# Four-layer graph network, two graphs per core: operand loads reordered, masked scores moved to SBUF, roundings on GpSimd, one scaling in four on ScalarE

## The chip, the cores and the metric

The kernel runs on the eight cores of one Trainium2 chip. Each core works alone on two of the sixteen graphs. The time of a run is the device time of the slowest core, in microseconds. The kernel before takes 106.99 us (median of three runs, 106.9 to 107.0).

## The reference

Per graph: 512 nodes with 64 channels, and a dense 512 x 512 matrix `adj` (symmetric in its pattern, not in its values; the diagonal is set). Four blocks follow each other, each with a residual:

- `h = max(layernorm(x), 0)` stands ahead of each block.
- Chebyshev, order 4: `L = I - D adj D` with `D` the inverse square roots of the row sums, and `x += sum_k T_k(L) h W_k + b`.
- Attention, two layers behind a tanh encoder: `q, k, v = tanh(h W + b)`, `att = softmax(q k^T * adj - 9e15 * (1 - adj))` over each row, `att v`; then a three-layer MLP on both layers' outputs, and `x += MLP`.
- Graph convolution with `adj + I` normalised by its row sums, a ReLU, and `x +=` the result.
- Last block: `t = adj h`, and `x += (t > 0.5 ? 1 : t * 0)`.

All inputs and outputs are fp32.

## The kernel before, in words

Every matrix product goes through TensorE. Where the result must be exact to fp32, an operand is held in two parts, a rounded one (`_hi`, type fp32r) and the remainder (`_lo`), and products of the parts are added up in PSUM. The 512 rows of a graph lie in four blocks of 128 partitions (block index `i` or `j`); many steps are done by halves of two blocks (`PARTS`, index `h`).

The order of work is written out by hand for each engine in `ORDER`: a list of step names such as `bias2.1-0` (step `bias2`, attention layer 1, graph 0). `run_steps` issues them in just that order, so each engine is a queue in order, and steps wait for each other through semaphores. The two graphs are interleaved so that one computes while the other waits.

Each graph owns four PSUM banks of 2 KB per partition (`bank`, index 0 to 3). They are used again and again by other steps, so many waits guard a bank. The score blocks use banks 1 and 2 in turn (`score_bank`), the turned (transposed) probabilities banks 3 and 0, the turned blocks of `adj` banks 0 and 1 (`adj_bank`).

Loads: SyncE's queue brings `x` of graph 0 (128 KB), four blocks of `adj` of graph 0 (256 KB each), four of graph 1, and the square weights (800 KB). ScalarE's queue brings `tall` (227.5 KB: the Chebyshev weights, 128 KB of it, then encoder weights, convolution weights and bias columns) and then `x` of graph 1.

Start: VectorE makes the layernorm (`stats`, `join`, `centre`, `norm`, `norm_low`) and combines the Chebyshev weights (`combine_orders`, `split_cheb`); TensorE turns the `adj` blocks (`turn_a`), ScalarE copies each turned block rounded (`copy_a`, `at_hi`), VectorE takes the remainder (`split_a`, `at_lo`). From block 2 on, `turn_a` waits for `split_a` of the block two before it, since the bank is shared. ScalarE also sums the rows (`row_sum`), GpSimd takes the roots and makes the mask's bias (`mask_bias`, tile `gate`). Then come three Chebyshev propagations (`prop0` to `prop2`, line L903, each followed by a `fold`).

Attention, per graph, layer and block i: `scores` (TensorE, PSUM), `mask` (VectorE, L761: scores times adj, in place in PSUM), `bias` (VectorE, L772: adds `gate` and takes the row's extreme, PSUM and SBUF in, `probs` in SBUF out), `exp` (ScalarE, L569), `scale` (VectorE: reciprocal L788 and L790), `turn` (TensorE, L1037), `copy_pt` (ScalarE, L576), `split_probs` (VectorE, L780), and `attend` (TensorE, L1051). Blocks 0 and 1 take the scores from plain fp32 `q_t` and `k_t`; blocks 2 and 3 take three products of parts. The parts are made so: ScalarE applies tanh twice to the same PSUM bank, once into fp32 (`k_t`, `v_n`) and once into the rounded tile (`round_k` L545, `round_v` L563), and GpSimd subtracts (`split_k` L455, `split_q` L459, `split_v` L465). `scores` of block 2 and 3 wait until `bias` has freed the bank two blocks before; `attend` waits for the last `bias` as well, since it writes into the score banks.

Of the kernel before, what the change touches and what calls it, by code (L numbers as in the profile page):

```python
# [30 lines left out]
BUSY = (8,)  # L31
EPS = 1e-5
# [17 lines left out]
        scores0.2-1 scores1.2-1 attend_0.2-0 turn3.2-0 values.2-1 scores2.2-1 turn0.2-1 scores3.2-1  # L50
        attend_1.2-0 mlp1_first_0-0 mlp1_0-0 mlp1_first_1-0 mlp1_1-0 turn1.2-1 mlp2_0-0 turn2.2-1 mlp2_1-0
        mlp3_0-0 turn3.2-1 attend_0.2-1 mlp3_1-0 mlp1_first_0-1 attend_1.2-1 mlp1_0-1 mlp1_first_1-1
# [64 lines left out]
PROPS = 5  # L117
# [98 lines left out]
def graph_layers(nc, x, adj, w_tall, w_square, out, K):  # L216
# [33 lines left out]
    with ExitStack() as ctx:  # L250
# [48 lines left out]
        def adj_bank(g, i):  # L299
            return g.bank[:, i % 2, :]  # L300
# [847 lines left out]
```

## Time and profile before

One profiled execution, page of the slowest core:

| what | us |
|---|---|
| median of three runs, not profiled | 106.99 |
| the profiled execution | 107.79 |
| span of its slowest core, core 3 | 106.0 |
| TensorE (PE) busy | 96.8 |
| VectorE (DVE) busy | 87.4 |
| ScalarE (ACT) busy | 64.6 |
| GpSimd (POOL) busy | 44.5 |

The span runs from the first to the last instruction of the core; 1.79 us of the execution lie around it. The granted TensorE clock is 1.00 on that core, the higher level (2.4 GHz). The chain that ended last is 72% TensorE, 10% a load of `adj`, 8% VectorE.

### The profile page before, as it was taken

How to read it: one execution, taken by the hardware profiler on the slowest of the kernel's cores; microseconds unless marked ns; L12 is line 12 of the kernel's file. 1: busy time of each engine (PE TensorE's matmuls, PEld its weight loads, DVE VectorE, ACT ScalarE, POOL GpSimd, SP SyncE). 2: the span in 40 equal slices, each digit the busy share in tenths (PEclk: the TensorE clock that was granted, in tenths of full speed). 3: DMA queues.
4: the chain of work that ended last, by engine and by line, in shares of the span. 5: the costliest groups of instructions: out<-in, count | busy, mean ns of one | idle time of the engine just before them, and what ended most of it. 6: DMA issues, size and time to landing. Idle time of an engine off the chain costs nothing.

```text
span 106.0 us, 2027 instructions; the slowest of 8 cores (104.3 to 106.0 us)
## 1 busy us (share of the span) xinstructions
PE 96.8 (91%) x648; PEld 81.1 (76%) x648; DVE 87.4 (82%) x326; ACT 64.6 (61%) x153; POOL 44.5 (42%) x77
## 2 busy tenths in 40 slices
PE   4949869999999995999999999999999998999990
PEld 1416669999998972677889598869898987998880
DVE  0399979889787489999999889899998875899932
ACT  3128784862322894999796989799988344211220
POOL 6057960494078568403304081507580060631500
PEclk9999999999999999999999999999999999999999
DMA  2898981000000000000000000000000000000011
GB/s 38 265 237 125 243 313 70 6 0 0 0 0 6 3 3 0 0 0 3 0 0 0 0 6 0 0 0 0 6 0 0 0 0 0 9 0 0 0 50 50
DMA packets 2314, 3.80 MB, mean 36 GB/s; under 512 B 256, under 2 KB 1152, under 8 KB 2304
## 3 DMA queue, kind: packets, MB, share of 16 engines
q1 hardware_dynamic: 1728, 3.18, 11.5%
q10 hardware_dynamic: 576, 0.50, 1.7%
q8 instruction: 5, 0.08, 0.3%
q14 instruction: 5, 0.04, 0.1%
HBM read 3.41 MB, written 0.26 MB: 35 GB/s over the span
## 4 chain that ended last, share of the span: by engine, by line
PE 72%; DMA 10%; DVE 8%; issue 2%; SPq 2%; ACT 2%; POOL 1%; DVEq 0%
PE banks_g L903 19%; PE banks_g L1051 11%; DMA a_nat_g<-adj 10%; PE banks_g L951 8%; PE banks_g L1037 7%; PE banks_g L1014 6%; PE banks_g L995 3%; PE banks_g L864 2%; DVE banks_g L761 2%; PE banks_g L1061 2%; PE banks_g L1065 2%; PE banks_g L987 2%; PE banks_g L980 2%; SPq L364 2%; PE banks_g L1070 1%
## 5 line engine op out<-in xcount | busy, mean ns | idle before, releaser
L389 POOL TENSOR_TENSOR rstd_g<-vareps_g,nhalf 128x2 f32<-128x2 f32 x16 | 11.9, 745 | 24.1 <-DVE vareps_g L650 24.1
L903 PE MATMUL banks_g<-at_hi_g,u_pair_g 128*128 128x256 f32 x80 | 20.7, 294 | 0.0
L903 PE MATMUL banks_g<-at_lo_g,u_pair_g 128*128 128x256 f32 x80 | 19.6, 281 | 0.0
L519 ACT ACTIVATE y_t_g<-banks_g 128x256 f32<-128x256 f32 x20 | 7.7, 384 | 18.4 <-PE banks_g L903 17.6
L903 PEld LDWEIGHTS banks_g<-at_hi_g,u_pair_g 128*128 128x128 f32 x80 | 15.1, 189 | 0.3 <-DVE u_pair_g L682 0.2
L903 PEld LDWEIGHTS banks_g<-at_lo_g,u_pair_g 128*128 128x128 f32 x80 | 15.1, 189 | 0.0
L780 DVE TENSOR_TENSOR pt_lo_g<-banks_g,pt_hi_g 128x512 fp32r<-128x512 f32 x16 | 10.8, 686 | 1.0 <-ACT pt_hi_g L576 1.0
L569 ACT ACTIVATE probs_g<-probs_g,negmax_g 128x512 f32<-128x512 f32 x16 | 11.5, 721 | 0.0
L761 DVE TENSOR_TENSOR banks_g<-banks_g,a_nat_g 128x512 f32<-128x512 f32 x16 | 11.1, 693 | 0.1
L772 DVE CUSTOM_DVE_ANT_0 probs_g<-banks_g,gate_g 128x512 f32<-128x512 f32 x16 | 11.0, 686 | 0.2
L576 ACT ACTIVATE pt_hi_g<-banks_g 128x512 fp32r<-128x512 f32 x16 | 9.6, 599 | 2.5 <-PE banks_g L1037 2.5
L1051 PE MATMUL banks_g<-pt_hi_g,v_hi_g 128*128 128x256 f32 x32 | 10.2, 319 | 0.0
L1037 PE MATMUL banks_g<-ident,probs_g 128*128 128x128 f32 x64 | 9.4, 275 | 0.1
L465 POOL TENSOR_TENSOR v_lo_g<-v_n_g,v_hi_g 128x512 fp32r<-128x512 f32 x4 | 5.4, 1347 | 9.0 <-ACT v_n_g L559 7.6
L1051 PE MATMUL banks_g<-pt_lo_g,v_hi_g 128*128 128x256 f32 x32 | 9.0, 282 | 0.0
L1051 PE MATMUL banks_g<-pt_hi_g,v_lo_g 128*128 128x256 f32 x32 | 9.0, 282 | 0.0
L1037 PEld LDWEIGHTS banks_g<-ident,probs_g 128*128 128x128 f32 x64 | 7.5, 141 | 1.9 <-DVE probs_g L790 0.5
L951 PE MATMUL banks_g<-ident_pair,y_t_g 128*128 128x64 f32 x64 | 8.9, 274 | 0.1
L951 PEld LDWEIGHTS banks_g<-ident_pair,y_t_g 128*128 128x128 f32 x64 | 8.1, 190 | 0.8 <-ACT y_t_g L519 0.8
L459 POOL TENSOR_TENSOR q_lo_g<-q_t_g,q_hi_g 128x256 fp32r<-128x256 f32 x4 | 3.0, 746 | 13.5 <-ACT q_hi_g L541 13.5
L790 DVE TENSOR_SCALAR probs_g<-probs_g,inv_total_g 128x512 f32<-128x512 f32 x16 | 7.8, 487 | 0.6
L850 PE MATMUL banks_g<-ones_row,ones_bf 128*128 128x512 bf16 x24 | 6.8, 444 | 1.4 <-POOL ones_row L377 1.4
(121 smaller groups left out, 251.7 us busy)
## 6 DMA issues: line engine op xcount, KB each, us to landing
a_nat_g<-adj SPq DMA_DIRECT2D x8, 256.0 KB, 9.5
square<-w_square SPq DMA_DIRECT2D x1, 800.0 KB, 12.0
tall<-w_tall ACTq DMA_DIRECT2D x1, 227.5 KB, 3.9
x_in_g<-x SPq DMA_DIRECT2D x1, 128.0 KB, 3.7
x_in_g<-x ACTq DMA_DIRECT2D x1, 128.0 KB, 5.4
out<-x_out_g SPq DMA_DIRECT2D x2, 64.0 KB, 1.6
out<-x_out_g ACTq DMA_DIRECT2D x2, 64.0 KB, 1.6
```

The source lines that it names most:

```text
L389: root = gp.tensor_tensor(g.rstd[:, r], g.vareps[:, r], nhalf[:, 0:ROWS], ALU.pow)
L519: sc.activation(g.y_t[:, cols(h)], y_bank(g, h), ACT.Copy).then_inc(g.y_copied, 1)
L569: sc.activation(g.probs[:, i, :], g.probs[:, i, :], ACT.Exp, bias=g.negmax[:, i:i + 1], scale=-1.0, accum_out=g.total[:, i:i + 1]).then_in ...
L576: sc.activation(g.pt_hi[:, :, block_cols(i)], turn_bank(g, a, i).rearrange("p (j n) -> p j n", n=P), ACT.Copy)\
L761: ve.tensor_tensor(score_bank(g, i), score_bank(g, i), g.a_nat[:, i, :], ALU.mult)\
L772: ve.tensor_tensor_reduce(g.probs[:, i, :], score_bank(g, i), g.gate[:, i, :], -1.0, 3.0e38, ALU.add, ALU.min, g.negmax[:, i:i + 1]).then_ ...
L780: ve.tensor_tensor(g.pt_lo[:, :, block_cols(i)], turn_bank(g, a, i).rearrange("p (j n) -> p j n", n=P), g.pt_hi[:, :, block_cols(i)].bitca ...
L790: ve.tensor_scalar(g.probs[:, i, :], g.probs[:, i, :], g.inv_total[:, i:i + 1], None, ALU.mult)\
L903: mm = te.matmul(y_bank(g, h), g.u_pair[:, j, :, :].rearrange("p a c -> p (a c)"), at[:, j, cols(h)], start=(j == 0 and at is g.at_hi), st ...
L951: mm = te.matmul(to[:, i, :], g.y_t[:, block_cols(h * ROWS + i)], by, start=not cheb, stop=True, skip_group_check=cheb)
L1037: mm = te.transpose(turn_bank(g, a, i)[:, block_cols(j)], g.probs[:, i, block_cols(j)], ident[:])
L1051: mm = te.matmul(pv_bank(g, h), v[:, block_cols(j)], pt[:, j, cols(h)], start=(j == 0 and n == 0), stop=(j == RB - 1 and n == 2))
```

## The change

- Loads: `x` of graph 1 goes from ScalarE's queue to SyncE's, behind the four blocks of `adj` of graph 0. `tall` is cut in two transfers: the Chebyshev columns (128 KB) stay first on ScalarE's queue, the rest (99.5 KB) goes to SyncE's queue behind all of `adj`; who needs the rest waits for `narrow_in`.
- Blocks 2 and 3 of graph 0's `adj` are turned into banks 2 and 3 of graph 1, so they wait for no `split_a`; graph 1's first `ht_cheb` steps wait until those banks are read.
[...]
- `round_k` and `round_v` go from a second tanh on ScalarE to a copy on GpSimd (128 x 512, fp32 to fp32r), followed by the same subtraction.
- `mask` writes into `probs` (SBUF) instead of back into PSUM, and `bias` reads `probs` and `gate`, both in SBUF. `scores` and `attend` wait for `mask` only.
- The scaling of block 3 (`ACT_SCALES = (3,)`) is an activation on ScalarE; VectorE keeps its reciprocal.
- Propagation 0's first half is cut in two steps by column half (`propagate_early`), each waiting only for the blocks it reads.
- All five orders are rewritten.

```diff
-            return g.bank[:, i % 2, :]
+            return graphs[-1].bank[:, i, :] if g.n == 0 and i >= 2 else g.bank[:, i % 2, :]
 ...
             for g in graphs:
-                if g.n == 0:
-                    sp.dma_start(g.x_in[:], x[g.n]).then_inc(g.x_loaded, 16)
+                sp.dma_start(g.x_in[:], x[g.n]).then_inc(g.x_loaded, 16)
                 for i in range(RB):
                     sp.dma_start(g.a_nat[:, i, :], adj[g.n][:, i, :]).then_inc(g.a_loaded[i], 16)
+            sp.dma_start(tall[:, K * C:], w_tall[:, K * C:]).then_inc(narrow_in, 16)
 ...
-            act.dma_start(tall[:], w_tall).then_inc(tall_in, 16)
-            for g in graphs[1:]:
-                act.dma_start(g.x_in[:], x[g.n]).then_inc(g.x_loaded, 16)
+            act.dma_start(tall[:, 0:K * C], w_tall[:, 0:K * C]).then_inc(tall_in, 16)
 ...
+            def combine_orders(_):          # on GpSimd
+                pool.wait_ge(tall_in, 16)
+                c = [cheb_ws[:, k, :] for k in range(K)]
+                gp.tensor_tensor(c[0], c[0], c[1], ALU.add).then_inc(orders_done, 1)
+                gp.tensor_tensor(high_orders[:], c[2], c[3], ALU.add).then_inc(orders_done, 1)
+                gp.tensor_scalar(order_parts[:, 0, :], c[2], -4.0, None, ALU.mult).then_inc(orders_done, 1)
 ...
+            def round_k(g, a):
+                pool.wait_ge(g.k_done, a + 1)
+                gp.tensor_copy(g.k_hi[:], g.k_t[:]).then_inc(g.k_high, 1)
 ...
+            def round_v(g, a):
+                pool.wait_ge(g.v_done, a + 1)
+                gp.tensor_copy(g.v_hi[:], g.v_n[:]).then_inc(g.v_high, 1)
 ...
+            def scale_probs(i):             # on ScalarE, i = 3
+                def f(g, a):
+                    act.wait_ge(g.inv_done, 4 * a + i + 1)
+                    sc.activation(g.probs[:, i, :], g.probs[:, i, :], ACT.Copy, scale=g.inv_total[:, i:i + 1])\
+                        .then_inc(g.act_scaled, 1)
 ...
-                    ve.tensor_tensor(score_bank(g, i), score_bank(g, i), g.a_nat[:, i, :], ALU.mult)\
+                    ve.tensor_tensor(g.probs[:, i, :], score_bank(g, i), g.a_nat[:, i, :], ALU.mult)\
                         .then_inc(g.masked, 1)
 ...
-                    ve.tensor_tensor_reduce(g.probs[:, i, :], score_bank(g, i), g.gate[:, i, :], -1.0, 3.0e38,
+                    ve.tensor_tensor_reduce(g.probs[:, i, :], g.probs[:, i, :], g.gate[:, i, :], -1.0, 3.0e38,
                                             ALU.add, ALU.min, g.negmax[:, i:i + 1]).then_inc(g.biased, 1)
 ...
+            def propagate_early(g, h):
+                wait_operand(g, 0, 0)
+                pe.wait_ge(g.a_low, ROWS * (h + 1))
+                add_product(g, 0, h, range(ROWS))
 ...
                     if i >= 2:
-                        pe.wait_ge(g.biased, 4 * a + i - 1)
+                        pe.wait_ge(g.masked, 4 * a + i - 1)
```

Of the new orders, the stretches that the prediction speaks of:

```
tensor:  ... turn_a3-0 cheb_weights_0-0 ht_cheb_1-0 turn_a0-1 cheb_weights_1-0 turn_a1-1
         prop0_first_1-0 prop0_first_0-0 prop0_0-0 prop0_1-0 ht_cheb_0-1 fold0_0-0 ...
         values.1-0 scores0.1-0 ht_enc_0-1 ht_enc_1-1 scores1.1-0 encode_0-1 encode_1-1 scores2.1-0
         scores3.1-0 keys_0.1-1 queries_0.1-1 keys_1.1-1 queries_1.1-1 turn0.1-0 values.1-1 turn1.1-0 ...
vector:  ... norm_cheb_1-0 split_a0-0 split_a1-0 split_cheb-0 stats_cheb_0-1 norm_low_cheb_1-0 ...
         norm_low_enc_0-1 norm_low_enc_1-1 mask0.1-0 bias0.1-0 mask1.1-0 bias1.1-0 mask2.1-0 mask3.1-0
         scale0.1-0 scale1.1-0 bias2.1-0 bias3.1-0 split_probs0.1-0 ...
gpsimd:  ... root_enc_0-1 root_enc_1-1 round_k.1-0 split_k.1-0 split_q.1-0 mask_bias2-0 add_mlp_bias-0
         mask_bias2-1 round_v.1-0 mask_bias3-0 round_k.1-1 split_v.1-0 more_roots-1 split_q.1-1
         split_k.1-1 round_v.1-1 split_v.1-1 mask_bias3-1 round_k.2-0 split_q.2-0 split_k.2-0 ...
```

## Rows read from the trace of the kernel before

**Rows 1.** Windows of core 3: from:to, length, busy PE, PEld, DVE, ACT, POOL, clock, DMA, GB/s.

```profile
0.00:14.20 14.20, 9.96 (x51) 5.42 (x51) 9.56 (x52) 7.19 (x17) 8.62 (x21) 1.00 0.81 194
39.80:47.50 7.70, 6.26 (x30) 4.22 (x29) 7.51 (x17) 6.19 (x17) 3.57 (x4) 1.00 0.00 0
47.50:80.00 32.50, 32.50 (x204) 27.00 (x204) 30.90 (x78) 28.74 (x69) 13.09 (x15) 1.00 0.01 1
41.50:81.00 39.50, 39.07 (x237) 31.79 (x237) 37.68 (x95) 35.39 (x85) 15.00 (x17) 1.00 0.00 1
```

**Rows 2.** The chain that ended last, core 3: start, length, what.

```profile
3.04 11.12 DMA a_nat_g<-adj
...
40.80 0.82 DVE h_pair_g L682
...
47.48 0.66 PE banks_g L1037 x4
...
86.65 0.45 PE banks_g L1065 x2
```

**Rows 3.** Timeline of core 3, VectorE and GpSimd: start, length, instruction.

```profile
5.49 1.29 POOL L389 TENSOR_TENSOR rstd_g<-vareps_g,nhalf 128x2 f32<-128x2 f32 x1 [2.72 <-DVE vareps_g L650]
...
21.78 0.74 POOL L407 TENSOR_TENSOR x_b_g<-x_in_g,square 128x256 f32<-128x256 f32 x1
22.04 0.63 DVE L742 TENSOR_TENSOR u_pair_g<-u_g,u_pair_g 128x128 fp32r<-128x128 f32 x1
...
23.45 0.29 DVE L742 TENSOR_TENSOR u_pair_g<-u_g,u_pair_g 128x128 fp32r<-128x128 f32 x1
...
39.46 1.26 POOL L455 TENSOR_TENSOR k_lo_g<-k_t_g,k_hi_g 128x512 fp32r<-128x512 f32 x1 [0.41 <-ACT k_hi_g L545]
39.50 2.11 DVE L682 TENSOR_TENSOR h_pair_g<-h_nat_g,h_pair_g 128x128 fp32r<-128x128 f32 x2
40.69 0.77 POOL L459 TENSOR_TENSOR q_lo_g<-q_t_g,q_hi_g 128x256 fp32r<-128x256 f32 x1
...
49.99 1.27 POOL L455 TENSOR_TENSOR k_lo_g<-k_t_g,k_hi_g 128x512 fp32r<-128x512 f32 x1
50.35 0.68 DVE L772 CUSTOM_DVE_ANT_0 probs_g<-banks_g,gate_g 128x512 f32<-128x512 f32 x1
```

**Rows 4.** Timeline of core 5, the same VectorE step.

```profile
38.44 1.56 DVE L682 TENSOR_TENSOR h_pair_g<-h_nat_g,h_pair_g 128x128 fp32r<-128x128 f32 x2
```

**Rows 5.** Groups by form, core 3: shapes, count, busy us, mean ns, idle before.

```profile
L465 POOL TENSOR_TENSOR v_lo_g<-v_n_g,v_hi_g 128x512 fp32r<-128x512 f32 x4 | 5.4, 1347 | 9.0 <-ACT v_n_g L559 7.6 <-ACT v_hi_g L563 1.4
L455 POOL TENSOR_TENSOR k_lo_g<-k_t_g,k_hi_g 128x512 fp32r<-128x512 f32 x4 | 5.1, 1276 | 0.4 <-ACT k_hi_g L545 0.4
L459 POOL TENSOR_TENSOR q_lo_g<-q_t_g,q_hi_g 128x256 fp32r<-128x256 f32 x4 | 3.0, 746 | 13.5 <-ACT q_hi_g L541 13.5
L469 POOL TENSOR_TENSOR x1b_g<-x_g,square 128x256 f32<-128x256 f32 x2 | 1.5, 740 | 0.0
L448 POOL TENSOR_SCALAR gate_g<-a_nat_g 128x512 f32<-128x512 f32 x1 | 0.6, 617 | 0.1
...
L772 DVE CUSTOM_DVE_ANT_0 probs_g<-banks_g,gate_g 128x512 f32<-128x512 f32 x16 | 11.0, 686 | 0.2
...
L438 POOL TENSOR_TENSOR ident_pair<-ident 128x64 f32<-128x64 f32 x1 | 0.3, 320 | 0.0
L431 POOL CAST enc_hi<-tall 128x128 fp32r<-128x128 f32 x1 | 0.3, 289 | 0.0
```

**Rows 6.** Spans of cores, their granted clock.

```profile
core 3: 106.0 us, clock 1.000
...
core 5: 104.3 us, clock 0.998
```

**Rows 7.** The page's DMA issues: count, KB each, median us to landing.

```profile
tall<-w_tall ACTq DMA_DIRECT2D x1, 227.5 KB, 3.9
```

**Rows 8.** One line, L790: min/median/max ns, first and last start.

```profile
L790 DVE TENSOR_SCALAR probs_g<-probs_g,inv_total_g x16: 485/486/489, 45.1 to 80.1; 128x512 f32<-128x512 f32 x16
```

More of the change, by code:

```diff
@@ new lines @@
+    "gpsimd": """
+        prepare_identities-0 root_cheb_0-0 root_cheb_1-0 combine_orders-0 roots_0-0 mask_bias0-0 roots_1-0
+        mask_bias1-0 root_cheb_0-1 root_cheb_1-1 roots_0-1 mask_bias0-1 roots_1-1 more_roots-0
+        add_cheb_bias-1 add_cheb_bias-0 mask_bias1-1 prepare_enc-0 root_enc_0-0 root_enc_1-0 root_enc_0-1
+        root_enc_1-1 round_k.1-0 split_k.1-0 split_q.1-0 mask_bias2-0 add_mlp_bias-0 mask_bias2-1
+        round_v.1-0 mask_bias3-0 round_k.1-1 split_v.1-0 more_roots-1 split_q.1-1 split_k.1-1 round_v.1-1
+        split_v.1-1 mask_bias3-1 round_k.2-0 split_q.2-0 split_k.2-0 round_v.2-0 split_v.2-0 split_q.2-1
+        round_k.2-1 split_k.2-1 round_v.2-1 add_mlp_bias-1 split_v.2-1 root_gcn_0-0 scale_gcn_0-0
+        root_gcn_1-0 scale_gcn_1-0 root_gcn_0-1 scale_gcn_0-1 root_gcn_1-1 scale_gcn_1-1 root_last_0-0
+        root_last_1-0 root_last_0-1 root_last_1-1""".split(),
@@ L476, in _ @@
                 "add_mlp_bias": add_mlp_bias, **{f"mask_bias{i}": mask_bias(i) for i in range(RB)},
-                "prepare_identities": prepare_identities, "prepare_enc": prepare_enc,
-                **layer(0, split_q=split_q, split_k=split_k, split_v=split_v),
-                **layer(1, split_q=split_q, split_k=split_k, split_v=split_v),
-            }, graphs, once=("prepare_identities", "prepare_enc"))
+                "prepare_identities": prepare_identities, "combine_orders": combine_orders, "prepare_enc": prepare_enc,
+                **layer(0, split_q=split_q, split_k=split_k, split_v=split_v, round_k=round_k, round_v=round_v),
+                **layer(1, split_q=split_q, split_k=split_k, split_v=split_v, round_k=round_k, round_v=round_v),
+            }, graphs, once=("prepare_identities", "prepare_enc", "combine_orders"))
         @block.scalar
@@ L542, in round_q @@
                     .then_inc(g.q_done, 1)
-            def round_k(g, a):
-                sc.activation(g.k_hi[:], k_bank(g, a), ACT.Tanh, bias=k_bs[a]).then_inc(g.k_done, 1)
             def lay_bias(g, a):
@@ L838, in _ @@
                           last_end=last_end, add_last=add_last),
-                **{f"split_a{i}": split_a(i) for i in range(RB)}, "combine_orders": combine_orders, "split_cheb": split_cheb,
+                **{f"split_a{i}": split_a(i) for i in range(RB)}, "split_cheb": split_cheb,
                 **layer(0, **attention), **layer(1, **attention),
-            }, graphs, once=("combine_orders", "split_cheb"))
+            }, graphs, once=("split_cheb",))
         @block.tensor
@@ L870, in f @@
                     pe.wait_ge(g.h_ready, nth(l, h))
+                    if l == NORM_CHEB and g.n:
+                        pe.wait_ge(graphs[0].a_low, 3 + h)
                     for i in range(ROWS):
```

220 lines of the change are left out of this document (106 added, 114 removed).

## The prediction

> **What bounds the kernel now.** I read the windows first, then the chain, then the timeline around the one gap. TensorE is the bound from 14.2 us on. In 47.5 to 80 us it is busy for all 32.50 us [rows 1], and the chain stays on it from 47.48 to past 86.65 us [rows 2]. Two stretches are not full. Ahead of 14.2 us the core lives on loads: the chain follows one block of `adj` for 11.12 us [rows 2], and TensorE works for 9.96 of 14.20 us [rows 1], much of it its warm-up products. From 39.8 to 47.5 us it is busy for 6.26 of 7.70 us [rows 1]; the chain there runs through VectorE's L682 [rows 2].
>
> Why L682 is late is the clue to the whole change. It is a subtraction of 128 x 128 with both inputs in SBUF; its like, L742, takes 0.29 us when GpSimd does nothing wide [rows 3]. Two L682 took 2.11 us while GpSimd ran k_lo (1.26 us) and then q_lo (0.77 us) beside them, and L742 took 0.63 us beside GpSimd's L407, which ended at 22.52 [rows 3]. On core 5 one of the two slipped in first and the pair took 1.56 us [rows 4]; that core's span is also short [rows 6]. The `bias` step L772 has one input in PSUM: it started 0.36 us into a k_lo of 1.27 us and took its usual 0.68 [rows 3, 5]. So in this trace a VectorE instruction with two SBUF inputs stands still until GpSimd's running wide instruction ends, and one with a PSUM input does not.
>
> VectorE is almost a second bound: from 41.5 to 81 us it is busy 37.68 of 39.50 us, so 1.82 us are idle [rows 1]. GpSimd is busy for 15.00 us of that stretch [rows 1].
>
> **The change part by part.** The sum is made on the profiled execution: 107.79 us, of which 106.0 is the span and 1.79 lies around it. The median of the runs without profile is 106.99, 0.80 less; I carry the difference over to it.
>
> *Loads.* The block for which the chain waits is graph 1's first. Ahead of it stand, before, x of graph 0 (128 KB), four blocks of 256, itself, `tall` of 227.5 and x of graph 1: 1763 KB in 11.12 us, 159 KB a us [rows 2, 7]. The change takes 99.5 KB from there, 0.6 us. TensorE does not get all: the turning of graph 1's first half moves behind propagation 0, two transposes, about 0.2 us of work that the wait used to cover. So -0.3 us, between -1.4 (cores whose first block is late gain from x and the rest of `tall` both leaving, 227 KB at that rate) and +0.5 (next item).
>
> *Four banks, order sums.* Turned blocks 2 and 3 no longer wait for VectorE, but the chain waits for a load there, not for a bank: 0. The order sums leave VectorE and cost GpSimd eleven instructions of at most 0.32 us, 3.5 us [rows 5], behind two roots. `split_cheb` waits for them, and behind it on VectorE stand graph 1's stats (which wait for the now late x), the low part for the second half, and split_a2 and split_a3. The first root starts at 5.49 and takes 1.29 us [rows 3]; a second of 0.7 and the 3.5 put the end near 11 us, and the load is due at about 3.04 + 11.12 - 0.6 = 13.6: hidden, for 0. If GpSimd is slower or x later than that, up to 0.5 us of it shows.
>
> *The gap at 40 us.* The keys go first now and the roots for graph 1 come a little earlier, but a copy of 128 x 512 stands ahead of k_lo, and that too reads SBUF beside L682. A cast of 128 columns takes 0.289 us and an instruction of one input and 512 columns 0.617 [rows 5]; with the same slope I take 0.69 for the copy. The second L682 still waits for k_lo. GpSimd used to stand idle for 0.41 us ahead of k_lo [rows 3], and the keys' tanh no longer follows the queries' two; against that stands the copy. I estimate the end of the pair some 0.9 us earlier; between the scores and the first turned block TensorE also has graph 1's keys, queries and third and fourth score blocks as filler. TensorE's loss there is 1.44 us of idle time [rows 1]: I take half, -0.7 us, between -1.44 and 0.
>
> *VectorE loses four scalings* (block 3, two graphs, two layers): 4 x 0.486 [rows 8], each less the 0.08 by which it overlaps its neighbour, -1.6 us of its time. ScalarE loses eight tanh and gains four copies; it has time (35.39 of 39.5 us before, with the eight) [rows 1].
>
> *The bias step moves both inputs into SBUF.* Its own length should stay, since L742 shows nothing extra for two SBUF inputs when it runs alone [rows 3]. But it now falls under the standstill read above. Wide GpSimd work in the attention stretch: v_lo 5.4, k_lo 5.1, q_lo 3.0, the x1b sums 1.5, four mask biases of 0.617 (2.5, three of them moved in by the new order), and eight copies of 0.69 (5.5): 23.0 us [rows 5], 58% of 39.5. A bias that starts at a random time meets one with a chance of 0.58 and waits for its rest, half of a length that is 0.9 on the mean and more for the long ones: 0.5 us. The bounds are 0 (no bias falls on GpSimd's work) and one whole k_lo of 1.28 us for each of 16, 20 us. The meetings that the trace shows added 0.35, 1.1 and 0.5 us, so 0.5 is near the rows [rows 2, 3]. 16 x 0.58 x 0.5 = 4.6 us of VectorE's time. The first ones are due by the orders: GpSimd goes from round_k through split_k, split_q and mask_bias2 without a pause, just where bias0 and bias1 of graph 0 stand, and the next is held in the same way by split_v.
>
> *Banks set free by the mask* instead of the bias: 0. TensorE has no wait there that the chain shows between 47.5 and 80 us; it is worth something only where TensorE stood idle, which the gap's term holds.
>
> *Sum.* VectorE, the engine that these terms fill: -1.6 + 4.6 = +3.0, of which its idle 1.82 us can take about 1.2 (the gaps don't all lie where they are wanted): +1.8 on the path. With -0.3 and -0.7: **+0.8 us**. 107.79 + 0.8 = 108.6 with the profile, 107.8 without.
>
> The rule of the Trainium skill, SBUF — State Buffer, section "Who interferes with whom", says that a VectorE instruction with two SBUF inputs and a GpSimd instruction that reads SBUF exclude each other, and that the one issued second blocks until the first is over. By that rule, the trace agrees: 2.11 us for two L682 against 0.29 for one alone. The page also counts a tensor_scalar in a two-port mode among those that block; that would be the scalings, and no row here shows one of them start inside a wide GpSimd instruction.
>
> **The rivals.**
>
> *A: the bias steps miss GpSimd's work, and TensorE keeps the bound.* In the trace the 16 scalings, spread over 45.1 to 80.1 us, all have their plain length [rows 8], although GpSimd is busy for 15.00 of 39.50 us [rows 1]: an order can go around it. If the meetings come to 1.5 us in all, VectorE stays inside its idle time (1.5 - 1.6 is below zero) and TensorE gets the start and the gap, plus other stalls of the rewritten stage before: -0.3 to -0.8, -0.7 to -1.4, together about -1.5: 105.5 us. The turning point is where the waits outgrow 1.6 + 1.2 + 1.0 = 3.8 us, a quarter of a us for each bias. Against it: GpSimd's wide work grows by half in a stretch in which VectorE is hardly idle.
>
> *B: the scalings are held as well.* Twelve remain on VectorE, and 12 x 0.58 x 0.5 is another 3.5 us if they obey the same exclusion: half of it, since some of that waiting replaces the other, gives 109.6 us. For it: the exclusion is about SBUF, and they read it. Against it: all 16 took 485 to 489 ns [rows 8], though none of them had a start inside a wide GpSimd instruction to show it.
>
> *C: the bias runs at half its rate with two SBUF inputs.* From 0.29 us at 128 columns to 0.69 at 512 a column costs 1.04 ns [rows 3, 5]; a second pass over 512 columns is 0.53 us for each of 16, 8.5 us: 115 us. The Trainium skill, Vector Engine (DVE) Microarchitecture Reference, section "Points that are easy to get wrong", says that a two-tensor form with two SBUF sources that are not bf16 halves its throughput for want of a port for the accumulator. Against it: L742 with such sources does not, though it has no accumulator.
>
> *D: no net change:* start and gap pay for the waits.
>
> **How the numbers follow.** Forecast case (waits of some 4 to 6 us, 107.3 to 108.8): 0.40. A: 0.36. B: 0.12. C: 0.04. D: 0.08. The likeliest is 107.8 with its own range 107.3 to 108.8. The range for 8 in 10 leaves out C, the best end of A and the far end of B: 105.1 to 109.6. A measurement of this kernel can tell 0.2% (0.21 us) from nothing. Slower by more than that: 0.40 + 0.12 + 0.04 = 0.56, less a little for the forecast case's low edge: 0.55. Faster: 0.37 with D's edge. Same: 0.08.
>
> **What would show it.** Right: L772 has a mean well over 0.69 us with single ones over 1.2, each beside a running GpSimd instruction of L455, L465 or the copies; VectorE is full from 41 to 82 us and TensorE is idle now and then behind a scaling or a split; the scalings keep 487 ns. Start: graph 1's first block lands about 0.5 us earlier on the core where it is waited for; TensorE's first propagation follows a turn, not `split_cheb`. Gap: the second L682 ends about 0.9 us earlier relative to the first scores. Wrong would be: L772 at 0.69 throughout (then A), or at 1.2 even where GpSimd is idle (C), or a chain that goes through `split_cheb` and graph 1's x near 11 us.

## The result and the profile after

The kernel after takes **111.44 us** (median of four runs, 111.31 to 111.52) against 107.00 us for the kernel before, run beside it (106.9 to 107.31): ratio 1.041, 95% interval 1.039 to 1.043. It is slower by 4.4 us; the forecast was slower by 0.8. In the profiled execution (111.49 us) the slowest core's span is 109.7 us, so again 1.79 us lie around it. The granted clock is 0.997 to 1.000 on all cores: nothing of the difference is clock.

The page of after, its engine totals and the chain of waits by engine and line:

```profile
PE 98.8 (90%) x648; PEld 81.5 (74%) x648; DVE 91.1 (83%) x314; ACT 62.4 (57%) x149; POOL 55.4 (51%) x96
...
DVE 38%; PE 37%; DMA 8%; POOL 6%; issue 4%; SPq 2%; ACT 2%; DVEq 0%; POOLq 0%
```

Before, the chain was TensorE for 72% and VectorE for 8%. Now VectorE holds as much of it as TensorE. The windows of [rows 1], on core 1 of after:

```profile
39.80:47.50 7.70, 6.65 (x34) 4.75 (x33) 7.49 (x15) 5.93 (x15) 6.88 (x9) 1.00 0.00 0
47.50:80.00 32.50, 29.62 (x177) 23.04 (x176) 31.64 (x67) 25.05 (x59) 18.96 (x21) 1.00 0.01 1
```

In 47.5 to 80 us TensorE was busy for all 32.50 us; it now stands idle for 2.88 of them, VectorE has less than a us left, and GpSimd went from 13.09 to 18.96 us. The groups by form that answer to [rows 5, 8], core 1, 38 to 88 us:

```profile
L785 DVE CUSTOM_DVE_ANT_0 probs_g<-probs_g,gate_g 128x512 f32<-128x512 f32 x16 | 14.5, 922 | 0.4 <-DVE probs_g L774 0.2
L804 DVE TENSOR_SCALAR probs_g<-probs_g,inv_total_g 128x512 f32<-128x512 f32 x12 | 8.1, 676 | 0.4
...
L494 POOL TENSOR_TENSOR v_lo_g<-v_n_g,v_hi_g 128x512 fp32r<-128x512 f32 x4 | 5.7, 1429 | 0.2
L470 POOL TENSOR_SCALAR gate_g<-a_nat_g 128x512 f32<-128x512 f32 x4 | 3.6, 907 | 0.3
L490 POOL CAST v_hi_g<-v_n_g 128x512 fp32r<-128x512 f32 x4 | 2.6, 651 | 5.5 <-ACT v_n_g L583 5.5
L476 POOL CAST k_hi_g<-k_t_g 128x512 fp32r<-128x512 f32 x4 | 2.4, 610 | 2.5 <-ACT k_t_g L565 2.5
```

`bias` (L785) went from 686 to 922 ns on the mean, and the twelve `scale` left on VectorE (L804) from 486 to 676. So both are held. The bias line alone, in ns, with min, median and max of its 16:

```profile
L785 DVE CUSTOM_DVE_ANT_0 probs_g<-probs_g,gate_g x16: 679/694/1755, 41.8 to 80.8; 128x512 f32<-128x512 f32 x16
```

Nine keep their old length of 0.68 to 0.69 us and seven take 0.82 to 1.755, 0.53 us too long on the mean. Of the twelve scalings four take 0.81 to 1.31 us, 0.57 too long on the mean. That is a standstill, not a slower instruction. The timeline of core 1 shows who stands beside them:

```profile
47.34 1.75 DVE L785 CUSTOM_DVE_ANT_0 probs_g<-probs_g,gate_g 128x512 f32<-128x512 f32 x1
...
68.16 0.69 DVE L785 CUSTOM_DVE_ANT_0 probs_g<-probs_g,gate_g 128x512 f32<-128x512 f32 x1
68.97 1.31 DVE L804 TENSOR_SCALAR probs_g<-probs_g,inv_total_g 128x512 f32<-128x512 f32 x1
70.39 0.49 DVE L804 TENSOR_SCALAR probs_g<-probs_g,inv_total_g 128x512 f32<-128x512 f32 x1
...
47.10 1.44 POOL L494 TENSOR_TENSOR v_lo_g<-v_n_g,v_hi_g 128x512 fp32r<-128x512 f32 x1
...
68.29 1.70 POOL L494 TENSOR_TENSOR v_lo_g<-v_n_g,v_hi_g 128x512 fp32r<-128x512 f32 x1
```

The bias of 47.34 started 0.24 us into v_lo; v_lo ended at 48.54, and the bias ended 0.55 us later. The scaling of 68.97 stood still until v_lo ended at 69.99 and ended at 70.28; the next one, at 70.39 with GpSimd idle, took 0.49. The blocking goes both ways: this v_lo started at 68.29 inside a bias and took 1.70 instead of 1.3 us. The rule of the Trainium skill, SBUF — State Buffer, section "Who interferes with whom", has tensor_scalar in a two-port mode among the instructions that lock the shared pair and adds that issue order decides who blocks; the trace agrees, 1.31 us against 0.49.

The standstill has a second way into the time, of which no term of the prediction speaks. Near the end of the attention stage the chain leaves VectorE and goes through GpSimd (core 1, but the same on all eight):

```profile
74.09 1.24 POOL q_lo_g L485
75.33 0.56 POOL k_hi_g L476
75.97 1.71 POOL k_lo_g L481
77.81 0.47 PE banks_g L1036
```

q_lo started 0.05 us behind the start of a bias and took 1.24 us, where it took 0.75 on the mean before [rows 5]; k_lo started 0.11 us into the next bias and took 1.71 instead of 1.28. TensorE stood idle for 0.99 us until k_lo was there. Before, it never waited for k_lo in this stretch. Of the 2.88 us that TensorE is idle on core 1 between 47.5 and 80 us, 0.99 end with k_lo, 0.69 with a scaling, 0.62 with a mask and 0.57 with a copy on ScalarE.

For the rest I cut the span at the same events in every profiled run: from the span's start to the start of the first turned block of probabilities, from there to the start of the last one (the attention stage), and from there to the end of TensorE's work (the tail; some 2.8 us of other engines' work follow). The figures are medians over the cores whose mean granted clock is above 0.99.

| kernel | 1st turned block at | attention stage | tail | time, ratio |
|---|---|---|---|---|
| before | 45.95 | 34.63 | 21.71 | 106.99 |
| after | 45.89 | 38.53 | 21.80 | 111.44, 1.041 |
| bias in PSUM (after) | 45.95 | 36.69 | 21.80 | 110.98, 1.033 |
| roundings on ScalarE (after) | 45.65 | 39.39 | 21.80 | 111.82, 1.045 |
| both (after) | 46.16 | 38.01 | 21.80 | 112.42, 1.050 |
| x early (after) | 46.35 | 38.52 | 21.81 | 111.98, 1.047 |
| small GpSimd work (after) | 44.82 | 34.23 | 21.81 | 106.19, 0.992 |
| the same, bias in PSUM | 45.05 | 36.34 | 21.82 | 110.21, 1.031 |
| bias in SBUF (before) | 45.37 | 38.31 | 21.70 | 110.75, 1.033 |
| the same, early release | 45.59 | 38.30 | 21.72 | 110.75, 1.036 |
| roundings on GpSimd (before) | 46.05 | 35.73 | 21.71 | 108.69, 1.015 |
| start part only (before) | 46.09 | 34.61 | 21.72 | 107.79, 1.005 |
| orders only (before) | 46.56 | 41.23 | 21.74 | 117.63, 1.087 |
| keys' remainder held (before) | 44.38 | 34.84 | 21.71 | 105.82, 0.986 |
| held, and tall cut | 43.79 | 34.84 | 21.70 | 105.62, 0.988 |

Ratios are against the kernel before, run beside each on the same chip; its medians there were 106.99, 107.23, 106.93 and 107.14. Some executions run in a slower state, with a lower clock on the cores of a die; the ratios leave them out, the medians do not, so that 117.63 us goes with 1.087. The three times inside a row come from one profiled execution each, and for the orders alone from one core of it. TensorE's first propagation starts at 15.46 us before and at 14.97 with the keys' remainder held (medians of the cores), though up to there the two kernels are the same: a difference of half a us in the first column can be the execution's and not the kernel's.

### The profile page after: what moved, and what is told of

It reads as the page before. It is cut to its first block, busy times and chain, and to the rows that moved or that the text cites. A ratio compares the mean times of both kernels' runs of the same rounds, so it can differ in the third digit from the quotient of the medians.

```text
span 109.7 us, 2033 instructions; the slowest of 8 cores (108.4 to 109.7 us)
## 1 busy us (share of the span) xinstructions
PE 98.8 (90%) x648; PEld 81.5 (74%) x648; DVE 91.1 (83%) x314; ACT 62.4 (57%) x149; POOL 55.4 (51%) x96
## 4 chain that ended last, share of the span: by engine, by line
DVE 38%; PE 37%; DMA 8%; POOL 6%; issue 4%; SPq 2%; ACT 2%; DVEq 0%; POOLq 0%
PE banks_g L920 14%; DVE probs_g L785 10%; DMA x_in_g<-x 8%; PE banks_g L972 6%; DVE probs_g L774 6%; DVE pt_lo_g L793 5%; PE banks_g L1072 4%; DVE probs_g L804 4%; POOL rstd_g L393 3%; PE banks_g L1058 2%; PE banks_g L1082 2%; PE banks_g L1086 2%; DVE stats_g L662 2%; SPq L367 2%; POOL k_lo_g L481 2%
## 5 line engine op out<-in xcount | busy, mean ns | idle before, releaser
L393 POOL TENSOR_TENSOR rstd_g<-vareps_g,nhalf 128x2 f32<-128x2 f32 x16 | 11.1, 699 | 30.2 <-DVE vareps_g L678 30.1
L785 DVE CUSTOM_DVE_ANT_0 probs_g<-probs_g,gate_g 128x512 f32<-128x512 f32 x16 | 14.5, 922 | 0.4 <-DVE probs_g L774 0.2
L774 DVE TENSOR_TENSOR probs_g<-banks_g,a_nat_g 128x512 f32<-128x512 f32 x16 | 10.8, 681 | 0.3 <-PE banks_g L1038 0.2
L864 PE MATMUL banks_g<-ones_row,ones_bf 128*128 128x512 bf16 x24 | 7.5, 479 | 1.4 <-POOL ones_row L381 1.4
L804 DVE TENSOR_SCALAR probs_g<-probs_g,inv_total_g 128x512 f32<-128x512 f32 x12 | 8.1, 676 | 0.4
L1032 PE MATMUL banks_g<-k_t_g,q_t_g 128*128 128x512 f32 x16 | 7.7, 593 | 0.0
L520 ACT ACTIVATE probs_g<-a_nat_g 128x512 f32<-128x512 f32 x8 | 5.1, 637 | 3.2 <-DMA a_nat_g<-adj 3.2
## 6 DMA issues: line engine op xcount, KB each, us to landing
tall<-w_tall SPq DMA_DIRECT2D x1, 99.5 KB, 8.3
```

Source lines behind the costliest of these rows:

```text
L393: root = gp.tensor_tensor(g.rstd[:, r], g.vareps[:, r], nhalf[:, 0:ROWS], ALU.pow)
L774: ve.tensor_tensor(g.probs[:, i, :], score_bank(g, i), g.a_nat[:, i, :], ALU.mult)\
L785: ve.tensor_tensor_reduce(g.probs[:, i, :], g.probs[:, i, :], g.gate[:, i, :], -1.0, 3.0e38, ALU.add, ALU.min, g.negmax[:, i:i + 1]).then_ ...
L804: ve.tensor_scalar(g.probs[:, i, :], g.probs[:, i, :], g.inv_total[:, i:i + 1], None, ALU.mult)\
L1032: te.matmul(score_bank(g, i), g.q_t[:, rows], g.k_t[:], start=True, stop=True)\
```

## The experiments

**Undoing parts of after.** The bias alone goes back to PSUM:

```diff
-ve.tensor_tensor(g.probs[:, i, :], score_bank(g, i), g.a_nat[:, i, :], ALU.mult)
+ve.tensor_tensor(score_bank(g, i), score_bank(g, i), g.a_nat[:, i, :], ALU.mult)
-ve.tensor_tensor_reduce(g.probs[:, i, :], g.probs[:, i, :], g.gate[:, i, :], ...)
+ve.tensor_tensor_reduce(g.probs[:, i, :], score_bank(g, i), g.gate[:, i, :], ...)
-pe.wait_ge(g.masked, 4 * a + i - 1)      # and in attend
+pe.wait_ge(g.biased, 4 * a + i - 1)
```

> The changed kernel, but mask writes back into PSUM and bias reads PSUM and gate as before; scores and attend therefore wait for bias again. All orders stay. Exclusion theory (a VectorE instruction with two SBUF inputs stands still beside a wide GpSimd one): the bias step falls from a mean of 0.92 us to 0.69, 16 x 0.24 = 3.8 us of VectorE's time, and since VectorE is the chain there, 2.5 to 3.5 us of the time: 108 to 109 us; the scalings stay long (0.68 us). Order theory (the new attention orders cost the time, whatever the operands): within 0.5 us of 111.4. Late low parts theory (the roundings on GpSimd deliver k_lo and v_lo late): also within 0.5 us of 111.4.

Measured: 110.98 us (109.72 to 111.19), ratio 1.033 (1.026 to 1.039), above the 108 to 109 of the exclusion theory. The bias is at its old length again, the scalings are still held, on core 1:

```profile
L785 DVE CUSTOM_DVE_ANT_0 probs_g<-banks_g,gate_g 128x512 f32<-128x512 f32 x16 | 10.7, 687 | 0.5 <-issue 0.3
...
L804 DVE TENSOR_SCALAR probs_g<-probs_g,inv_total_g 128x512 f32<-128x512 f32 x12 | 6.5, 540 | 0.4
```

These two groups gave VectorE back 22.6 - 17.2 = 5.4 us, but the stage got only 1.84 shorter, and two cores showed a clock of 0.984 and spans of 109.4 and 109.2 us beside 107.1 to 107.6 of the others. Something else had come in; the last two runs on after tell what. In the next two runs the roundings go back to ScalarE (a second tanh, `round_k` and `round_v` as in the kernel before), without and with the edit above.

> The changed kernel, but k and v are rounded on ScalarE by a second tanh as before, right behind the first one, instead of by GpSimd. Bias stays with two SBUF inputs. Exclusion theory: GpSimd's wide work falls by eight copies, 5.0 of some 25 us, and the bias and scaling steps meet it less often; their 6.1 us of extra length falls by a quarter to a half, 1.5 to 3 us: 108.5 to 110 us. Late low parts theory: TensorE's wait for k_lo near 77 us goes and with it 1 us or more while bias keeps its mean of 0.92. Order theory: nothing, 111.4.

> The changed kernel with both of the above: bias from PSUM, roundings on ScalarE. What is left of the change is the loads, the four banks, the order sums on GpSimd, the scaling of block 3 on ScalarE, and the orders. Exclusion theory: bias at 0.69, scalings near 0.49 to 0.55, the attention stage back to its old length: 107.0 to 107.8 us, the rest being the Chebyshev stage, where the new orders cost about 1.2 us against 0.6 to 0.8 us gained at the start and 0.8 in the gap at 40 us. Order theory: still 110 us or more.

Measured: 111.82 us (ratio 1.045) and 112.42 us (1.050). Neither helps, and both lie outside what the exclusion theory had forecast. With the roundings gone from GpSimd TensorE no longer waits for k_lo, as the theory of the late low parts had it, but the time did not fall. The bias still took 993 ns on the mean (core 1) and the scalings 523: as many biases were held as in after, 7 of 16, and each for longer, 0.70 us against 0.53. With both undone the trace says what is missing (core 6, the list of waits, 46 to 88 us):

```profile
PEld banks_g L1043 <- DVE negmax_g L790: 2.6, 1, 2.6
```

One wait of 2.6 us, of the third score block for a bias that stands two steps further back in VectorE's new order.

**The same parts from the side of before.** The bias in SBUF alone (the two VectorE lines of the diff above, the other way round, old orders and old waits):

> The kernel before, but mask writes into probs in SBUF and bias reads probs and gate, both in SBUF; nothing else, the waits included. Exclusion theory: each bias that starts inside one of GpSimd's splits waits; in the trace of before about seven of the 16 do (at 41.5, 43.7, 50.4, 55.9, 61.4, 66.5, 71.9, 76.3 us), for 0.3 to 1.0 us each: 3 to 4 us of VectorE's time, of which 1.8 us can go into its idle time: 108.5 to 110 us, bias mean 0.85 to 0.95. Order theory and late low parts theory: 107.0, bias at 0.69. Half rate for two SBUF inputs: bias at 1.2 us even where GpSimd is idle, over 113 us.

Measured: 110.75 us, ratio 1.033 (1.030 to 1.037); stage 38.31 against 34.63. One edit with no new instruction costs 3.7 us of stage, somewhat more than was expected:

```profile
L772 DVE CUSTOM_DVE_ANT_0 probs_g<-probs_g,gate_g 128x512 f32<-128x512 f32 x16 | 15.4, 960 | 0.2
L790 DVE TENSOR_SCALAR probs_g<-probs_g,inv_total_g 128x512 f32<-128x512 f32 x16 | 7.8, 487 | 0.6
...
PEld banks_g L1037 <- DVE probs_g L790: 3.9, 6, 1.0
```

16 x (960 - 686) = 4.4 us of VectorE, of which its idle time took 0.7. The scalings keep 487 ns in the old order. Then with the release by the mask:

> The kernel before with the mask written to SBUF and the bias read from there, old order (alone: 110.8 us), and now also the third and fourth score blocks and the attend steps waiting for the mask instead of the bias. Theory 1 (the early release is worth nothing while the next score block is rarely what TensorE waits for): 110.4 to 111.0. Theory 2 (score blocks held behind late biases are a large part of the 3.7 us lost there): 108.5 to 109.8. The scalings keep 487 ns, bias mean 0.9 to 1.0.

Measured: 110.75 us, stage 38.30: nothing. Theory 1 held. In the old order nobody waits for those banks.

The roundings alone on GpSimd:

> The kernel before, but k and v are rounded on GpSimd by a copy ahead of each split; bias still from PSUM, orders else as before. Exclusion theory: bias keeps 0.69; the 16 scalings are the ones that can now meet GpSimd, which is busy for five us more and at other times; if a third of them meet it at 0.4 us each, 2 us of VectorE's time: attention stage 34.6 to 36.5 us, in all 107 to 108.8. Late low parts theory: k_lo comes 0.5 us later each time and TensorE waits for it four times: at least 2 us whatever the scalings measure.

Measured: 108.69 us, ratio 1.015 (1.010 to 1.019). Time and stage (35.73 us) are in the range of the exclusion theory. The scalings take 522 ns, 16 x 0.036 = 0.6 us in all, the last pair of `h` 2.1 us as in [rows 3], the stage is 1.1 us longer. The rival has a part in it: TensorE waits for k_lo twice, 0.9 us in all, though k_lo itself keeps 1.27 to 1.39 us; here it is late by the copy ahead of it.

The new orders alone, first the part ahead of attention (loads, four banks, order sums, `propagate_early`, orders up to the encoder), then all orders with the bias, the roundings and all 16 scalings as in before:

> The kernel before from the first attention step on (orders and instructions), with the changed start in front: late x, two tall transfers, four banks, order sums on GpSimd, propagation 0 in halves, and the new orders up to there; all mask biases before attention. Theory from the stages of the two traces: first propagation 1.4 us earlier, Chebyshev stage 1.8 us longer (0.7 of it is work moved behind the first propagation, the rest stalls), attention at 34.6: 107.2 to 107.8 us. Rival (the attention stage suffers from what the start leaves behind): the attention stage over 36 us, in all over 109.

> The changed kernel with bias from PSUM, roundings on ScalarE and all four scalings on VectorE: each instruction of the attention stage is as before, and only its order is the new one. I measure the stage from the first turned block of probabilities to the last: 34.6 us before, 38.5 changed, 36.7 with bias from PSUM, 38.0 with bias and roundings undone. Exclusion theory alone: back to 34.6 to 35.5, in all 107.5 to 108.5 us. Order theory beside it (the new orders are worth less without the early release of the banks, in that TensorE's third score block now waits for a bias that stands far behind on VectorE): 37 us or more, in all 110 to 111.5.

Measured: 107.79 us, ratio 1.005 (1.003 to 1.007), with the first turned block at 46.09 against 45.95, in the forecast range; and 117.63 us, ratio 1.087, longer than either theory had it. In the latter the 16 scalings take 713 ns on the mean on core 7 and the bias 685:

```profile
L809 DVE TENSOR_SCALAR probs_g<-probs_g,inv_total_g 128x512 f32<-128x512 f32 x16 | 11.4, 713 | 0.6
...
PEld banks_g L1043 <- DVE negmax_g L790: 4.5, 4, 3.1
```

GpSimd did the same wide work there as before the change, but for three mask biases (1.9 us) that the new order moves into the stage, and the scalings lost 16 x 0.227 = 3.6 us to it: that they kept 487 ns before was the order's doing. TensorE also waits for biases, the wait that the run with both undone showed. Only core 7 kept a full clock, so this run's whole time also holds lost clock, and no run parts these three.

**The standstill taken away.** One wait added to the kernel before, which puts k_lo of graph 0 behind the two subtractions that it held:

```diff
 def split_k(g, a):
+    if g.n == 0 and a == 0:
+        pool.wait_ge(graphs[1].h_ready, nth(NORM_ENC, PARTS - 1))
```

> The kernel before, but GpSimd's first split_k (layer 1, graph 0) waits until VectorE has made both low parts of graph 1's normalised rows (norm_low, L682). Exclusion theory: the two L682 take 0.28 us each instead of 2.11 together, TensorE's gap from first values to first turned block falls from 8.88 us by 0.7 to 1.3 us, k_lo comes 0.6 us later, still ahead of the third score block: 105.7 to 106.4 us. Rival (L682 is long for another reason, or VectorE is the bound there): 107.0.

Measured: **105.82 us** (105.57 to 106.2), ratio 0.986 (0.983 to 0.989), faster than both kernels. Its timeline, core 3:

```profile
38.35 0.49 DVE L684 TENSOR_TENSOR h_pair_g<-h_nat_g,h_pair_g 128x128 fp32r<-128x128 f32 x2
...
38.98 1.27 POOL L457 TENSOR_TENSOR k_lo_g<-k_t_g,k_hi_g 128x512 fp32r<-128x512 f32 x1 [1.08 <-DVE h_pair_g L684]
```

The pair takes 0.49 us instead of the 2.11 of [rows 3], and the time is in the range of the exclusion theory. The first turned block comes 1.57 us earlier, but 0.49 of it stood already at the first propagation, where the two kernels are the same; 1.08 us are left for the wait. GpSimd now stands idle for 1.08 us ahead of k_lo instead of 0.41 [rows 3], and the stage is 0.2 longer. With `tall` also cut in two (x of graph 1 stays early):

> The kernel before with two edits: the first keys' remainder on GpSimd is held until graph 1's h pair is written (alone: 105.8 us), and tall cut in two transfers, the second behind all of adj, x of graph 1 staying on ScalarE's queue. If graph 1's first block of adj binds the start, 99.5 KB fewer ahead of it bring 0.3 to 0.6 us: 105.2 to 105.5. If the loads' sum does not bind there, 105.8 unchanged.

Measured: 105.62 us (105.45 to 105.7), ratio 0.988 (0.986 to 0.990). That lies between its two forecasts, 105.2 to 105.5 and 105.8. The first turned block is another 0.59 us earlier on the median of the cores of one execution, hardly more than two executions differ without any edit, and the ratio is the same as without the cut, so no gain in time is shown.

Then in after. First GpSimd's copies and remainders cut to 8 columns each:

```diff
-gp.tensor_copy(g.k_hi[:], g.k_t[:]).then_inc(g.k_high, 1)
+gp.tensor_copy(g.k_hi[:, 0:8], g.k_t[:, 0:8]).then_inc(g.k_high, 1)
 ...                                        # k_lo, q_lo, v_hi, v_lo likewise
+gp.memset(tile[:].bitcast(F32), 0.0)       # the ten tiles, once
```

> The kernel after, with its order and all its waits, but GpSimd's copies and remainders of keys, queries and values cut to 8 columns each (the rest of those tiles is zero, so most of the low parts and of the rounded keys and values is left out of the result). GpSimd keeps its mask biases and the x1b sums. Theory 1 (standstill beside GpSimd's wide work is the whole loss of the attention stage): bias means 0.70 to 0.73, scalings 0.50 to 0.53 us, the stretch from the first to the last turned block of probabilities shrinks from 38.5 to 34.6 to 35.5 us, and the time is 107.0 to 108.5. Theory 2 (part of the loss is the rewritten attention order itself, as the kernel with the bias back in PSUM, which regained only 1.8 us, could mean): the stretch stays above 36.5 us and the time above 109.

Measured: 119.48 us, from which neither theory can be read, by the run's own fault. The ten zeroings stood in one piece ahead of the encoder's roots and left TensorE idle (windows of core 0, then core 2):

```profile
30.00:34.00 4.00, 1.54 (x12) 1.19 (x10) 3.31 (x5) 0.74 (x2) 3.60 (x7) 1.00 0.00 0
34.00:38.00 4.00, 2.34 (x11) 2.34 (x12) 3.23 (x18) 0.00 (x0) 0.88 (x1) 0.54 0.02 4
50.00:60.00 10.00, 10.00 (x54) 8.08 (x53) 9.02 (x24) 8.22 (x19) 4.45 (x12) 0.81 0.00 1
```
```profile
50.00:60.00 10.00, 9.99 (x66) 8.32 (x66) 9.55 (x25) 8.61 (x21) 4.25 (x11) 1.00 0.01 2
```

After 1.54 busy us in 4, core 0's clock falls nearly to the lower level, 1.2 GHz (the mean of the next window is 0.54), and its mean is 0.81 for the whole stage; core 2, busy for only 1.11 us of the same first window, is back at the full 2.4 GHz. Cores 2 and 3 have the stage at 34.21 us, but after a stop that let the other engines run ahead. So the zeroings were moved into GpSimd's idle time:

> As the run with GpSimd's copies and remainders cut to 8 columns (the same low and rounded parts are left out), but the ten zeroings, which there ran in one piece ahead of the encoder's roots and left TensorE idle for some 4 us before the attention stage, lie in GpSimd's idle time instead: four behind the identities, six behind the first root of graph 1. Theory 1 (exclusion is the whole loss of the attention stage): the granted clock stays at 1.0, the stage from first to last turned block takes 34.0 to 34.8 us, as on the cores at full clock of that run, and the time is 106.8 to 108.0. Theory 2 (the shorter stage came from the late start, with much work already done ahead of it): stage above 36 us, time above 108.5.

Measured: **106.19 us** (105.91 to 106.23), ratio 0.992 (0.989 to 0.995), stage 34.23. Theory 1 held for the stage, and the time came out even below its range. Core 4:

```profile
L798 DVE CUSTOM_DVE_ANT_0 probs_g<-probs_g,gate_g 128x512 f32<-128x512 f32 x16 | 11.3, 727 | 0.5 <-issue 0.3
...
L817 DVE TENSOR_SCALAR probs_g<-probs_g,inv_total_g 128x512 f32<-128x512 f32 x12 | 5.8, 487 | 0.4
```

and TensorE on core 7 is full again:

```profile
47.50:80.00 32.50, 32.50 (x205) 26.98 (x204) 29.91 (x75) 28.91 (x69) 5.67 (x18) 1.00 0.00 1
```

With all its orders and waits, but with most of the wide work beside VectorE left out (the mask biases and the x1b sums stay, and the bias is still 0.04 us over its old length), the kernel after is 0.8% faster than before. The kernel before was not measured with the same work left out, so the 0.8% are no price of the new orders alone. The wide work is worth 111.44 - 106.19 = 5.25 us (by the two ratios, 0.049 of 107.0, the same): 4.3 in the stage, 1.07 ahead of it. That holds the standstill on both sides, 5.5 us of VectorE's work in the stage and some 0.9 us of q_lo and k_lo, and whatever GpSimd's own time costs without any standstill; this run does not part the two. Last, the bias of that kernel back in PSUM with the release by the bias:

> The same with little wide work on GpSimd, and the bias back in PSUM as well, with its banks released by the bias instead of the mask (the same low and rounded parts are left out). With the whole work on GpSimd, PSUM for the bias gave the stage 36.7 us. Theory 1 (what was left there of the loss is the later release of the banks, on which the new order relies): the stage stays at 36.0 to 36.8 us although nothing is held, time 109 to 110. Theory 2 (what was left is the held scalings and remainders): 34.2 to 35.0 us, time 107 to 108.

Measured: 110.21 us (110.03 to 110.31), stage 36.34 on the five cores at full clock, as theory 1 had it (the time is 0.2 above its range). Nothing is held (687 and 487 ns), and yet 2.1 us are lost. The wait of core 4:

```profile
PEld banks_g L1049 <- DVE negmax_g L798: 2.6, 1, 2.6
```

This is what the first experiment had run into. The new order puts `bias2` and `bias3` behind two scalings, and only the release by the mask makes that harmless. The hole also costs clock on some cores. Core 7 of this run:

```profile
52.00:56.00 4.00, 1.88 (x7) 1.41 (x7) 2.81 (x7) 0.83 (x3) 1.01 (x3) 0.82 0.01 4
56.00:60.00 4.00, 4.00 (x23) 3.82 (x22) 1.51 (x5) 2.41 (x7) 0.00 (x0) 0.75 0.00 0
```

Core 4 was busy for 2.08 us of the same window and kept 1.00; its span is 106.1 us, core 7's 108.2.

**The start.** The chain of after begins with x of graph 1, the transfer that was moved (core 1):

```profile
3.04 8.40 DMA x_in_g<-x
11.46 0.35 DVE stats_g L662 x2
...
14.29 0.69 DVE at_lo_g L717
...
15.12 2.14 PE banks_g L920 x16
```

So I put it back on ScalarE's queue:

> The kernel after with x of graph 1 back on ScalarE's queue, behind the Chebyshev columns. The chain of after starts with this transfer (it lands at 11.46 us) and goes through graph 1's layernorm into split_a2 and split_a3. Theory 1 (this transfer sets the start): the first propagation starts 0.3 to 0.8 us earlier than in after on the slow cores (15.1), time 0.3 to 0.6 less, about 111.0. Theory 2 (the start is bound by something beside it, blocks of adj or the weights' sums): within 0.2 of after, 111.4.

Measured: 111.98 us, ratio 1.047 (1.045 to 1.050). Both theories fell. The slowest core starts its first propagation 0.3 us earlier (14.80 against 15.12), but the median core 0.4 later (14.40 against 14.02), and the first turned block comes 0.46 later. The chain now starts with a block of `adj` (7.33 us) and goes through GpSimd's roots. Differences of 0.3 to 0.5 us in where a stage starts can be the execution's; the ratios, 1.047 against 1.041, do differ. So the late x was the better place by some 0.6%. That what I had read as the bound was merely the last of several loads that arrive together is my reading, and not shown.

## Why the prediction was wrong

The direction was right and the mechanism of the largest term was the one named, but the size was 3.6 us short. The step that failed is the term that was put at nothing: the scalings left on VectorE were to keep 487 ns, and they lost 2.3 us of VectorE's time. The start with the gap (0.9 us short), the idle time (0.6) and the carry to the median (0.75) failed with it, the bias was 0.8 too dear. By the terms of its sum, in medians over the cores:

| term | forecast | measured |
|---|---|---|
| start and gap, up to the first turned block | -1.0 | -0.1 |
| VectorE loses four scalings | -1.6 | -1.6 (taken over, not measured by itself) |
| bias held | +4.6 | 16 x 0.236 = +3.8 |
| remaining scalings held | 0 (rival B) | 12 x 0.190 = +2.3 |
| VectorE's idle time takes | -1.2 | -0.6 |
| attention stage, sum of the four above | +1.8 | +3.9 |
| tail | 0 | +0.1 |
| from the profiled execution to the median | -0.80 | -0.05 |

The measured parts of the span add up to 3.9 us, in medians over the cores; the two slowest cores differ by 109.7 - 106.0 = 3.7. What the idle time takes is what is left between VectorE's work and the stage.

- **Scalings.** This step failed outright: forecast 0, measured 12 x 0.190 = 2.3 us, in four standstills. All 16 took 485 to 489 ns [rows 8], and I let that speak against the exclusion, though I had written that none of them started inside wide GpSimd work, so the rows could not tell. They can be held like the bias. I gave B, with the page's rule beside it, 0.12; its mechanism is what happened, at 0.190 us each instead of 0.29. Its time of 109.6 is still 1.8 short, since it halved its own 3.5 us and took over the start, the gap and the carry.
- **Bias.** 0.236 us each against 0.29: the term was right to a fifth, with the mechanism as described, and not by two errors that cancel: 7 of 16 biases met wide work (0.44, forecast 0.58), and a meeting cost 0.53 us (forecast 0.5). What was left out is that GpSimd is held as well: q_lo and k_lo came late by 0.9 us, and TensorE waited 0.99 for them.
- **The idle time.** I let 1.2 us of the waits vanish in it. VectorE's net gain in work was -1.6 + 3.8 + 2.3 = 4.5 us and the stage grew by 3.9. In the single edit on before 0.7 of 4.4 vanished. Why the idle time took so little is open.
- **Start and gap.** Forecast -1.0, measured -0.1. Without the standstill the same kernel has the first turned block at 44.82 us, 1.13 earlier than before: what the reordering was to bring is there, and the wide work ate it, as the first propagation starts at 14.02 us in both. Against before it starts 1.44 us earlier (15.46), of which up to half a us can be the execution's; so the loads gave more than the 0.3 forecast. From there to the first turned block it took 30.5 us before, 30.8 with most of the wide work left out and 31.9 in after. The two L710 still take 1.55 us and the L701 ahead of them, one multiplication that I had not counted, 0.68 instead of 0.29 (core 1):

```profile
38.84 0.68 DVE L701 SCALAR_TENSOR_TENSOR h_pair_g<-centred_g,rstd_g 128x128 fp32r<-128x128 f32 x1 [0.19 <-POOL rstd_g L393]
...
39.64 1.55 DVE L710 TENSOR_TENSOR h_pair_g<-h_nat_g,h_pair_g 128x128 fp32r<-128x128 f32 x2
...
38.76 0.61 POOL L476 CAST k_hi_g<-k_t_g 128x512 fp32r<-128x512 f32 x1
39.45 1.40 POOL L481 TENSOR_TENSOR k_lo_g<-k_t_g,k_hi_g 128x512 fp32r<-128x512 f32 x1
```

- **Chain.** I expected the start's chain to go through `adj`; on core 1 it goes through graph 1's x at 11.46 us, which I had named as a sign of being wrong. The start part alone makes the kernel before 0.5% slower (107.79 against 107.23 us), at the upper bound that I had given it, though its first propagation starts at 13.93 us: all of the gain is lost between there and attention. One stall grew, TensorE's wait for a VectorE product near 32 us (0.98 us on core 2, 0.43 in after, none before); the rest is not worked out.
- **Banks set free by the mask: 0.** True for the old order, where the experiment gives 0.0. In the new one it is worth 2.1 us of stage and some clock (measured with the wide work left out); the forecast never depended on it, but the edit is not idle.
- **The carry.** I took 0.80 us off because the profiled execution of before was that much above the median. It belonged to that one execution; after's profiled execution and median differ by 0.05.
- **Rivals.** C is refuted: the bias's minimum with two SBUF inputs is 679 ns, as with one in PSUM (680 in the first experiment). The Trainium skill, Vector Engine (DVE) Microarchitecture Reference, section "Points that are easy to get wrong", says that `S2S2D2_STT`, a two-tensor form, halves its throughput with two SBUF sources that are not bf16. The measured length decides: if the rule covers the bias, it is not seen, nor in the scalar_tensor_tensor of L825, which takes 0.28 us at 128 columns with two such sources. A's condition did not come true; its 105.5 lies 0.7 below the 106.19 of the kernel with most of the wide work left out.
- **VectorE full from 41 to 82 us, TensorE idle now and then behind a scaling or a split:** as forecast for the first (0.86 us idle in 32.5); of TensorE's 2.88 us, 0.69 end with a scaling and 0.99 with a split, k_lo.

## What to carry to other kernels

An instruction that keeps its length in every row has shown only that the present order avoids what could hold it; when the order or the other engine's load changes, price it by what it reads, not by its rows. Wide GpSimd work beside a nearly full VectorE is paid on both sides: look for VectorE instructions without a PSUM operand, and either move the operand to PSUM or hold the GpSimd instruction back by one wait, which here brought 1.4%. Look also at what the held GpSimd instruction delivers, as TensorE may be waiting for it. And parts of a rewritten order hang together: undone one by one they looked harmful or useless, while with most of the GpSimd work left out the same orders ran in 106.19 us.

## What the runs showed of the hardware

A run of zeroings on GpSimd held one tiny VectorE instruction through all of it. Timeline of core 2 in the run with the zeroings in one piece; they follow each other from 27.67 on, and the last, at 31.86, ends at 32.38:

```profile
28.42 3.98 DVE L684 TENSOR_SCALAR vareps_g<-meanvar_g 128x2 f32<-128x2 f32 x1
28.49 3.92 DVE L685 TENSOR_TENSOR centred_g<-x_g,meanvar_g 128x128 f32<-128x128 f32 x1
...
31.86 0.52 POOL L469 MEMSET v_lo_g<- 128x512 f32 x1
```

A tensor_scalar of 128 x 2 took 3.98 us (0.16 elsewhere), and all behind it waited. It was not let in between the zeroings, although there are eight boundaries; each zeroing starts some 0.05 us before the one ahead of it ends. With the zeroings in idle time, VectorE instructions with two SBUF inputs ran beside them at their plain length (core 7):

```profile
16.53 0.28 DVE L723 TENSOR_TENSOR h_pair_g<-h_nat_g,h_pair_g 128x128 fp32r<-128x128 f32 x1
...
16.57 0.53 POOL L445 MEMSET q_lo_g<- 128x512 f32 x1
```

That fits the Trainium skill, SBUF — State Buffer, "Who interferes with whom": two SBUF inputs contend with a GpSimd instruction that reads SBUF, not with one that only writes, while a tensor_scalar in a two-port mode contends with GpSimd without that exception. The 0.28 and the 3.98 us are one case each.
